# A graph attention kernel: transposed rows of x from DRAM, and another order of the row statistics and norms

## The chip, the cores and the metric

One Trainium2 chip, of which the kernel uses one core. The metric is the time of one execution in microseconds (us) on the device. TensorE (PE) multiplies and transposes, VectorE (DVE) and ScalarE (ACT) work elementwise, GpSimd (POOL) issues the indirect gathers here, and SyncE (SP) issues most other transfers. The engines run side by side and wait for each other through semaphores.

## The reference, cut to what matters

x has 3125 rows of 256 values. There are 50000 edges (src, dst), sorted by dst, and the rows' own loops come on top.

```python
xn = layernorm(x)                              # no gain, no bias
h  = (xn @ W + b).reshape(n, 8, 32)            # 8 heads
e  = leaky_relu(sum(h * a_src)[src] + sum(h * a_trg)[trg]); e = exp(e - max(e))
gat = segment_sum(h[src] * (e / segment_sum(e, trg)[trg]), trg)
mix = hyperbolic_mixing(xn)                    # log map of xn onto the ball, qkv, batch norm,
                                               # linear attention, output product
x  = x + gat + mix
x  = x + experts(layernorm(x))                 # 8 dense experts of three layers, softmax gates
```

The log map multiplies each row of xn by a scale that depends on the row's norm alone. The batch norm of the mixing needs the mean and the covariance of all rows after this scale.

## The kernel before, in words

The 3125 rows are 25 tiles of 128 (the last has 53 rows). Every engine has its own program, written out by hand in the order in which it runs; semaphores join them. The stages, by the profile's time:

1. *Loads and first pass* (to 46.9 us). SyncE loads x in three parts of 8 tiles and a tail (line 373 and 375), then the targets dst, the edge lists and some weights. TensorE folds the layer norm's mean and the heads' vectors a_src and a_trg into the projection's weights `wx`. Then it alternates `turn` (two transposes of a tile of x, line 833) and `project` (line 840: the turned tile times `wx`, 272 columns); six turns run ahead of the projections (`AHEAD`). ScalarE copies each turned tile from PSUM to `FM` (line 535). VectorE takes the row statistics (line 1200), narrows the targets to 16 bits (line 1211), works out 1/std, and writes each projected row scaled by 1/std, plus a bias, to `ACC` (line 1252). ScalarE does the same for the target heads (`targets_part`, line 539). SyncE stores each written tile to a table in DRAM (line 405). The narrowed targets go out to DRAM ahead of the first of these stores, and behind the store of tile 11 (`TARGETS_IN`) two loads bring them back, spread over the partitions (line 409).
2. *Scales and norms.* Between its writes VectorE works out the scales of the log map: `row_norms` behind tile 5, `ball_ratio` behind 7, `small_norms` behind 9, `row_scales` behind 11. From tile 13 on (`EARLY_NORMS`) ScalarE scales a tile of x in place (`norm1`, line 547) beside each projected one; the other 12 follow in the second pass.
3. *Gathers.* GpSimd waits until all 25 stores have landed and then issues indirect gathers of the table's rows (line 494): the edges come in 33 groups (`NG`) of 12 chunks (`EC`) of 128 edges, one gather per chunk, into five buffers (`SLOTS`). Groups 0, 1 and 2 come at once; group 3 waits for the covariance (`cov_mm`); from group 5 on a group waits for the messages of group g - 2, and stops at chunk 5 until TensorE has looked up the targets of the next group and at chunk 9 until TensorE's `u_rows` of that round is done.
4. *Second pass* (to 113.9 us). TensorE turns all 25 scaled tiles again; ScalarE copies them to `FM`, VectorE subtracts the mean of the first tile from the rows, and TensorE sums the covariance over the tiles (line 875). Its first matmuls (line 855 and 857) are that mean, behind the first norm.
5. *Main loop* (to 705 us). Each round takes one group of edges (scores, exponentials, messages on VectorE at line 1425, sums by TensorE at line 919) and one tile of the mixing (TensorE lines 954, 965 and 972; ScalarE lines 601 to 626). ScalarE's copy of line 626 waits for TensorE's transposes of `out_features`.
6. *Experts* (to the end at 1145.4 us), where TensorE is busy nearly all of the time.

Of the kernel before, what the change touches and what calls it, by code (L numbers as in the profile page):

```python
# [58 lines left out]
AHEAD = 6  # L59
TURNED = 8  # L60
ROOT_AT = 5
LOG_AT = 7
TARGETS_IN = 11
EARLY_NORMS = 13
# [70 lines left out]
def program(nc, a, out):  # L135
    with ExitStack() as ctx:
# [163 lines left out]
        for names_ in (  # L300
            "x_pad x_last wa_in w_in b_in w_mix w_ffn edge_fill edges idn ablk_zero consts",
# [15 lines left out]
        x_part = [sem(f"x_part{i}") for i in range((NT - 1) // XT)]  # L317
        gath = [sem(f"gath{i}") for i in range(SLOTS)]
# [49 lines left out]
        def _(sp):  # L368
# [96 lines left out]
        def _(pool):  # L465
            g = nc.gpsimd
            chain = Chain(pool, s["gchain"])
            g.memset(x_in[:, NT - 1, 0:F], 0.0).then_inc(s["x_pad"], 1)
            g.memset(ablk[:, :, :], 0.0).then_inc(s["ablk_zero"], 1)
# [12 lines left out]
            def gather(grp):  # L482
                slot, t, paced = grp % SLOTS, grp - LEAD - MIX0, grp >= SLOTS
# [5 lines left out]
                for c in range(CHUNKS[grp]):  # L489
                    if paced and c == 5:  # L490
                        need(pool, s["hte_ready"], grp - LEAD + 2)
                    if paced and c == 9 and t < NT:
                        pool.wait_ge(s["u_mm"], 3 * t + 3)
# [3 lines left out]
                    ).then_inc(gath[slot], 16)  # L497
            pool.wait_ge(s["edges"], 16 * 6)
# [9 lines left out]
        def _(act):  # L508
# [23 lines left out]
            def turned(n):  # L532
                t = n % NT
                act.wait_ge(s["tr_done"], n + 1)
                A.copy(FM[:, :, t * P:(t + 1) * P], turn_bank(n)[:, 0:F].rearrange("p (k n) -> p k n", k=KC)).then_inc(s["fs_ready"], 1)
# [5 lines left out]
            def inverse_root(y, v, count):  # L541
                act.wait_ge(s["rsq_in"], count)
                chain.link(A.activation(nd["fsq"], v, ACT.Ln))
                A.activation(y, nd["fsq"], ACT.Exp, scale=-0.5).then_inc(s["rsq_out"], 1)
# [108 lines left out]
            act.wait_ge(s["rsq_in"], 4)  # L653
# [4 lines left out]
            for g in range(NG):  # L658
# [16 lines left out]
                if g == NA + MIX0 + 1:  # L675
                    act.wait_ge(s["rsq_in"], 5)
# [4 lines left out]
                if g == NT + MIX0:  # L681
                    act.wait_ge(s["rsq_in"], 6)
# [123 lines left out]
        def _(pe):  # L806
# [16 lines left out]
            def turn(n):  # L823
                t = n % NT
                if n >= NT:
                    pe.wait_ge(s["xs_ready"], t + 1)
                elif t == NT - 1:
                    pe.wait_ge(s["x_last"], 16)
                elif t % XT == 0:
                    pe.wait_ge(x_part[t // XT], 16)  # L830
                need(pe, s["fs_ready"], n - 1)
                for c in range(KC):
                    ins = T.transpose(turn_bank(n)[:, c * P:(c + 1) * P], x_in[:, t, c * P:(c + 1) * P], ident[:, :])  # L833
# [25 lines left out]
            for t in range(TURNED):  # L859
                turn(NT + t)  # L860
# [121 lines left out]
            for t in range(TURNED, NT):  # L982
                turn(NT + t)
# [8 lines left out]
            pe.wait_ge(s["fs_ready"], 2 * NT)  # L992
# [173 lines left out]
        def _(dve):  # L1166
# [9 lines left out]
            def mean_and_variance():  # L1176

                mean, var, d = mv[:, :, 0], mv[:, :, 1], nd["t2"]
                V.tensor_tensor(d, stats[:, :, 1], stats[:, :, 4], ALU.subtract)
                V.tensor_tensor(mean, stats[:, :, 1], stats[:, :, 4], ALU.add)  # L1180
                link(V.tensor_tensor(var, stats[:, :, 2], stats[:, :, 5], ALU.add))
# [27 lines left out]
            V.tensor_scalar(nd["t1"], var, LN_EPS, None, ALU.add).then_inc(s["rsq_in"], 1)  # L1209
# [11 lines left out]
            def ball_ratio():  # L1221
                dve.wait_ge(s["rsq_out"], 2)
# [17 lines left out]
            def row_scales():  # L1240
                f0, t1, series = nd["f0"], nd["t1"], nd["rs"]
                dve.wait_ge(s["rsq_out"], 3)
# [11 lines left out]
            def largest():  # L1254
                link(V.tensor_reduce(rng_i[:, 4:5], dst_rows, AX.X, ALU.max))
# [28 lines left out]
            link(V.scalar_tensor_tensor(out=exr[:, :, :], in0=exr[:, :, :], scalar=SLOPE, in1=exr[:, :, :], op0=ALU.mult, op1=ALU.max))  # L1284
# [577 lines left out]
```

## Time and profile before

| | us |
|---|---|
| median of 3 runs | 1147.33 (1146.57 to 1148.36) |
| profiled execution | 1147.32 |
| its span on the core | 1145.4 |
| TensorE busy | 939.8 (82%), 4984 matmuls and transposes |
| VectorE busy | 802.6 (70%) |
| ScalarE busy | 585.8 (51%) |
| GpSimd busy | 379.3 (33%), of it 391 gathers 376.6 |

A time in the trace is counted from the span's start. A busy share is the mean over stages that differ much, so what an edit is worth has to be read from the stage in which it lies. In a bracket such as [6.92 <-remote], the engine was idle for so many us before the instruction, and what follows the arrow ended that; "remote", and "another core or an unknown queue" in the chain of waits, mean that the profile found no instruction that ended just then. "issue" is time in which the engine waited for nothing that the profile shows. PEclk is the granted clock of TensorE, 1.00 being full speed.

### The profile page before, as it was taken

To read this page: it belongs to the slowest core of one execution; us is meant where nothing else is said; L and a number is where in the kernel's file an instruction comes from. 1 tells how busy PE (TensorE), PEld (TensorE's weight loads), DVE (VectorE), ACT (ScalarE), POOL (GpSimd) and SP (SyncE) were. 2 spreads that over 40 slices of the span, in tenths; PEclk is the share of its full clock that TensorE was granted. 3 is DMA by queue.
4 is the path that set the end of the run, shared out by engine and by line. 5 is a ranking of instruction groups with operands and counts; after the bars stand their busy time and mean duration, and the time that the engine had idled before them with its cause. 6 is when DMAs were issued, how large, how long until landed. Compare 5 with 4: busy or idle time off the path is not lost.

```text
span 1145.4 us, 14669 instructions
## 1 busy us (share of the span) xinstructions
PE 939.8 (82%) x4984; PEld 812.3 (71%) x4984; DVE 802.6 (70%) x1517; ACT 585.8 (51%) x1206; POOL 379.3 (33%) x408
## 2 busy tenths in 40 slices
PE   6926468977779787798777366899999999999998
PEld 5615457766667666676656245789889888898987
DVE  6713758776677676877768667878656577777777
ACT  4701015644446444464552435576765666666664
POOL 0271714656666676666656710000000000000000
PEclk9867779888899898998889677999999999999999
DMA  7441403434444344343445610120000000000003
GB/s 246 142 109 32 129 29 103 116 108 114 121 111 116 106 123 114 110 119 105 123 114 146 179 46 18 29 67 2 1 29 1 28 16 14 28 1 1 1 19 94
DMA packets 50361, 89.00 MB, mean 78 GB/s; under 512 B 9732, under 2 KB 33336, under 8 KB 50267
## 3 DMA queue, kind: packets, MB, share of 16 engines
q0 software_dynamic: 18768, 52.88, 16.9%
q1 hardware_dynamic: 30780, 34.66, 9.5%
q8 instruction: 51, 0.84, 0.3%
q14 instruction: 43, 0.35, 0.1%
q10 hardware_dynamic: 719, 0.27, 0.1%
HBM read 81.10 MB, written 6.68 MB: 77 GB/s over the span
## 4 chain that ended last, share of the span: by engine, by line
PE 51%; another core or an unknown queue 17%; ACT 16%; DVE 8%; issue 7%; DMA 0%; DVEq 0%; ACTq 0%
PE bank L1046 8%; PE bank L1048 8%; PE bank L1047 8%; PE bank L965 4%; PE bank L919 4%; ACT junk L601 3%; PE bank L1110 2%; PE bank L1113 2%; PE bank L954 2%; PE bank L840 2%; PE bank L875 1%; PE bank L833 1%; ACT TT L620 1%; PE bank L972 1%
## 5 line engine op out<-in xcount | busy, mean ns | idle before, releaser
L494 POOL DMA_INDIRECT G<-projected_rows,src_l x391 | 376.6, 963 | 286.7 <-issue 123.6
L744 ACT ACTIVATE hid<-bank,faff 128x512 f32<-128x512 f32 (+2 forms) x224 | 157.8, 723 | 113.0 <-PE bank L1048 111.2
L919 PE MATMUL bank<-G,oh 128*128 128x264 f32 x782 | 190.0, 400 | 29.3 <-issue 20.1
L919 PEld LDWEIGHTS bank<-G,oh 128*128 128x128 f32 x782 | 153.7, 198 | 58.1 <-issue 21.2
L1425 DVE TENSOR_TENSOR G<-G,bank 128x3072 f32<-128x3072 f32 (+1 forms) x33 | 109.1, 3306 | 0.0
L626 ACT COPY feat_rows<-bank 128x256 f32<-128x256 f32 x25 | 9.3, 373 | 181.2 <-remote 168.3
L1719 DVE TENSOR_TENSOR hil<-hid,hil 128x1024 fp32r<-128x1024 f32 (+2 forms) x56 | 60.8, 1086 | 48.1 <-ACT hil L752 48.1
L1046 PE MATMUL bank<-frh,ew 128*128 128x512 f32 (+3 forms) x228 | 84.6, 371 | 4.4 <-DVE frl L1694 4.4
L1047 PE MATMUL bank<-frl,ew 128*128 128x512 f32 (+3 forms) x228 | 83.3, 365 | 0.0
L1048 PE MATMUL bank<-frh,ew 128*128 128x512 f32 (+3 forms) x228 | 83.2, 365 | 0.0
L1046 PE MATMUL bank<-hil,ew 128*128 128x512 f32 (+2 forms) x224 | 81.6, 364 | 0.0
L972 PE MATMUL bank<-ip,U 128*128 128x128 f32 x100 | 21.7, 357 | 72.5 <-ACT feat_rows L626 71.9
L1048 PE MATMUL bank<-hil,ew 128*128 128x512 f32 (+2 forms) x224 | 81.2, 362 | 0.0
L1047 PE MATMUL bank<-hil,ew 128*128 128x512 f32 (+2 forms) x224 | 81.1, 362 | 0.0
L954 PE MATMUL bank<-feat_rows,wqkv 128*128 128x256 f32 (+1 forms) x312 | 73.2, 378 | 4.3 <-DVE baff L1526 2.8
L954 PEld LDWEIGHTS bank<-feat_rows,wqkv 128*128 128x128 f32 x312 | 59.0, 194 | 13.3 <-DVE baff L1526 2.9
L972 PEld LDWEIGHTS bank<-ip,U 128*128 128x128 f32 x100 | 14.4, 180 | 76.1 <-issue 76.1
L1739 DVE SCALAR_TENSOR_TENSOR feat_rows<-bank,gate,feat_rows 128x256 f32<-128x256 f32 (+1 forms) x117 | 56.6, 484 | 4.2
L1402 DVE TENSOR_TENSOR oh<-key,bank 128x1536 f32<-128x1536 f32 (+1 forms) x33 | 56.9, 1725 | 2.2 <-ACT bank L588 2.2
L1738 DVE SCALAR_TENSOR_TENSOR feat_rows<-bank,gate,feat_rows 128x256 f32<-128x256 f32 (+1 forms) x117 | 55.7, 476 | 0.0
L752 ACT CAST hil<-hid 128x1024 fp32r<-128x1024 f32 (+2 forms) x56 | 52.7, 941 | 4.7
L1719 DVE TENSOR_TENSOR even<-hid,even 128x1024 fp32r<-128x1024 f32 (+2 forms) x28 | 30.5, 1090 | 31.8 <-ACT even L752 31.7
(344 smaller groups left out, 2148.3 us busy)
## 6 DMA issues: line engine op xcount, KB each, us to landing
dstb<-targets SPq DMA_DIRECT2D x32, 384.0 KB, 5.4
G<-projected_rows,src_l POOLq DMA_INDIRECT x391
projected_rows<-sums SPq DMA_DIRECT2D x25, 132.0 KB, 2.2
x_in<-in_x SPq DMA_DIRECT2D x3, 1024.0 KB, 9.5
out<-feat_rows SPq DMA_DIRECT2D x23, 128.0 KB, 2.2
U<-in_x SPq DMA_DIRECT2D x4, 512.0 KB
TT<-in_W SPq DMA_DIRECT2D x8, 256.0 KB
wqkv<-in_W SPq DMA_DIRECT2D x8, 256.0 KB
```

What stands on the lines that cost most here:

```text
L494: g.indirect_dma_start(out=G[slot][:, c, :], out_offset=None, in_=table[:, :], in_offset=bass.IndirectOffsetOnAxis(ap=src_l[:, grp, c:c + ...
L744: A.activation(hid[layer][:, m, 0:cols], bank[2 * layer + m][:, 0:cols], ACT.Relu, bias=faff[:, 2 * layer + 1, j:j + 1], scale=faff[:, 2 * ...
L919: ins = T.matmul(b_seg[g % 2][:, 0:ROW], oh[g % 2][:, c, :], G[g % SLOTS][:, c, :], start=(c == 0), stop=(c == ch - 1))
L954: ins = T.matmul(b_z[:, i * 256:i * 256 + cols], wqkv[:, k, c * P:(c + 1) * P], FM[:, k, start:start + cols], start=(k == 0), stop=(k == K ...
L1046: T.matmul(out_, lh, rh, start=(k == 0), stop=False)
L1047: T.matmul(out_, lh, rl, start=False, stop=False)
L1048: return T.matmul(out_, ll, rh, start=False, stop=(k == KC - 1))
L1402: return V.tensor_tensor(out_, keys[:, :, None].broadcast_to([P, ch, P]), b_seg[par][:, ROWC:ROWC + P][:, None, :].broadcast_to([P, ch, P] ...
L1425: V.tensor_tensor(m3, m3, exps(par, ch)[:, :, :, None].broadcast_to([P, ch, H, DH]), ALU.mult).then_inc(s["msg_ready"], 1)
L1719: V.tensor_tensor(hidl[layer][par][:, :, 0:cols], hid[layer][:, :, 0:cols], hidh[layer][par][:, :, 0:cols].bitcast(F32), ALU.subtract).the ...
L1738: link(V.scalar_tensor_tensor(out=m, in0=high, scalar=gate[0:rows, t, e:e + 1], in1=m, op0=ALU.mult, op1=ALU.add))
L1739: ins = V.scalar_tensor_tensor(out=m, in0=low_, scalar=gate[0:rows, t, e:e + 1], in1=m, op0=ALU.mult, op1=ALU.add)
```

## The change

- *Loads.* The host lays out x a second time, transposed (`xT`). SyncE loads it into `FM` in three parts of 8, 8 and 9 tiles, each right behind the same part of x. GpSimd zeroes `FM` behind the last row. The 25 turns of the first pass and ScalarE's copies of them are gone, and `project` waits for the loads.
- *Banks.* The projection has eight PSUM banks instead of six, since the turns need none; the second pass turns into banks 6 and 7 as before.
- *Row statistics.* They are taken in three parts, each with its own mean and variance, root on ScalarE and one Newton step: the first ahead of the projected tiles, the second behind tile 3 (root finished behind 5), the third behind tile 10 (behind 12).
- *Scales and norms.* All of `row_norms`, `ball_ratio`, `small_norms` and `row_scales` stand behind the last projected tile, with the work on the heads between the first and the second. The norms start behind them; two run ahead of the turns (`LEADING`).
- *Targets.* GpSimd narrows them instead of VectorE. They go out to DRAM ahead of the store of tile 16, and the two loads come behind the store of tile 20 instead of 11.
- *Gathers.* The stops at chunk 5 and 9 begin with group 10 instead of group 5 (`settled`).

The counts that ScalarE and VectorE wait for are renumbered to fit; these lines, and the semaphores' declarations, are left out here.

```diff
-AHEAD = 6
+AHEAD = 8
+ROW_PARTS = [(0, 8), (8, 16), (16, NT)]
 TURNED = 8
-ROOT_AT = 5
-LOG_AT = 7
-TARGETS_IN = 11
-EARLY_NORMS = 13
+LEADING = 2
+STATS_AT = {3: 1, 10: 2}
+ROOTS_AT = {5: 1, 12: 2}
+TARGETS_IN = 20
...
-        def turn_bank(n):
-            return bank[n % 2] if n < NT else bank[6 + (n - NT) % 2]
+        def turn_bank(t):
+            return bank[6 + t % 2]
         def project_bank(t):
-            return bank[2 + t % AHEAD]
+            return bank[t % AHEAD]
 # SyncE
-            for part, t in zip(x_part, range(0, NT - 1, XT)):
-                sp.dma_start(x_in[:, t:t + XT, 0:F], a["x"][t * P:(t + XT) * P, :].rearrange("(t p) f -> p t f", p=P)).then_inc(part, 16)
-            sp.wait_ge(s["x_pad"], 1)
-            sp.dma_start(x_in[0:LASTN, NT - 1, 0:F], a["x"][full:N, :]).then_inc(s["x_last"], 16)
+            for i, (lo, hi) in enumerate(ROW_PARTS):
+                rows = a["x"][lo * P:(lo + XT) * P, :].rearrange("(t p) f -> p t f", p=P)
+                sp.dma_start(x_in[:, lo:lo + XT, 0:F], rows).then_inc(x_part[i], 16)
+                if hi == NT:
+                    sp.wait_ge(s["x_pad"], 1)
+                    sp.dma_start(x_in[0:LASTN, NT - 1, 0:F], a["x"][full:N, :]).then_inc(s["x_last"], 16)
+                cols_ = slice(lo * P, min(hi * P, N))
+                sp.dma_start(FM[:, :, cols_], a["xT"].rearrange("(k p) n -> p k n", p=P)[:, :, cols_]).then_inc(xt_part[i], 16)
...
-            sp.wait_ge(s["d16_ready"], 1)
-            sp.dma_start(dst16.rearrange("(g e) -> g e", e=EG), d16).then_inc(s["d16_out"], 16)
             for t in range(NT):
+                if t == TARGETS_IN - 4:
+                    sp.wait_ge(s["d16_ready"], 1)
+                    sp.dma_start(dst16.rearrange("(g e) -> g e", e=EG), d16).then_inc(s["d16_out"], 16)
 # GpSimd
+            g.memset(FM[:, :, N:NPAD], 0.0).then_inc(s["xt_pad"], 1)
...
-                slot, t, paced = grp % SLOTS, grp - LEAD - MIX0, grp >= SLOTS
+                slot, t, paced, settled = grp % SLOTS, grp - LEAD - MIX0, grp >= SLOTS, grp >= 2 * SLOTS
...
-                    if paced and c == 5:
+                    if settled and c == 5:
                         need(pool, s["hte_ready"], grp - LEAD + 2)
-                    if paced and c == 9 and t < NT:
+                    if settled and c == 9 and t < NT:
                         pool.wait_ge(s["u_mm"], 3 * t + 3)
...
+            pool.wait_ge(s["dst_in"], 48)
+            g.tensor_copy(d16, dst_rows).then_inc(s["d16_ready"], 1)
             pool.wait_ge(s["edges"], 16 * 6)
             pool.wait_ge(s["tout"], 16 * NT)
 # ScalarE
-            for t in range(2 * AHEAD - 2):
-                turned(t)
-            inverse_root(nd["rstd"], nd["t1"], 1)
-            for t in range(2 * AHEAD - 2, 2 * AHEAD):
-                turned(t)
+            inverse_root(nd["rstd"], nd["t1"], 1, slice(*ROW_PARTS[0]))
             for t in range(NT):
                 targets_part(t)
-                if AHEAD - 1 <= t < NT - AHEAD - 1:
-                    turned(t + AHEAD + 1)
-                if t == ROOT_AT:
-                    inverse_root(nd["n"], nd["n2"], 2)
-                if t == LOG_AT + 2:
-                    act.wait_ge(s["rsq_in"], 3)
-                    A.activation(nd["t1"], nd["t0"], ACT.Ln).then_inc(s["rsq_out"], 1)
-                if t == EARLY_NORMS:
-                    act.wait_ge(s["rows_in"], 1)
-                if t >= EARLY_NORMS:
-                    norm1(t - EARLY_NORMS)
+                if t in STATS_AT:
+                    inverse_root(nd["rstd"], nd["t1"], STATS_AT[t] + 1, slice(*ROW_PARTS[STATS_AT[t]]))
+            inverse_root(nd["n"], nd["n2"], 4)
+            act.wait_ge(s["rsq_in"], 5)
+            A.activation(nd["t1"], nd["t0"], ACT.Ln).then_inc(s["rsq_out"], 1)
+            act.wait_ge(s["rows_in"], 1)
+            for t in range(LEADING):
+                norm1(t)
             for t in range(NT):
-                if t + NT - EARLY_NORMS < NT:
-                    norm1(t + NT - EARLY_NORMS)
-                turned(NT + t)
+                if t + LEADING < NT:
+                    norm1(t + LEADING)
+                turned(t)
 # TensorE
             def project(t):
-                pe.wait_ge(s["fs_ready"], t + 1)
+                for i, (lo, hi) in enumerate(ROW_PARTS):
+                    if t == lo:
+                        pe.wait_ge(xt_part[i], 16)
...
-            for t in range(AHEAD):
-                turn(t)
             pe.wait_ge(s["wx_ready"], 3)
             for t in range(NT):
                 project(t)
-                if t + AHEAD < NT:
-                    turn(t + AHEAD)
 # VectorE
-            for n, part in enumerate(x_part):
-                dve.wait_ge(part, 16)
-                for j in range(XT):
-                    row_stats(n * XT + j)
-            dve.wait_ge(s["x_last"], 16)
-            link(row_stats(NT - 1))
-            mean_and_variance()
...
-            dve.wait_ge(s["dst_in"], 48)
-            V.tensor_copy(d16, dst_rows).then_inc(s["d16_ready"], 1)
-            dve.wait_ge(s["rsq_out"], 1)
-            newton(nd["rstd"], nd["t1"], nd["t0"])
+            def part_stats(i):
+                lo, hi = ROW_PARTS[i]
+                dve.wait_ge(x_part[i], 16)
+                for t in range(lo, hi):
+                    if t == NT - 1:
+                        dve.wait_ge(s["x_last"], 16)
+                    ins = row_stats(t)
+                link(ins)
+                mean_and_variance(slice(lo, hi))
+                V.tensor_scalar(nd["t1"][:, lo:hi], mv[:, lo:hi, 1], LN_EPS, None, ALU.add).then_inc(s["rsq_in"], 1)
+            def part_roots(i):
+                tiles = slice(*ROW_PARTS[i])
+                dve.wait_ge(s["rsq_out"], i + 1)
+                newton(nd["rstd"][:, tiles], nd["t1"][:, tiles], nd["t0"][:, tiles])
...
-            between = {ROOT_AT: row_norms, LOG_AT: ball_ratio, 9: small_norms, 11: row_scales}
+            part_stats(0)
+            part_roots(0)
             for t in range(NT):
                 project(t)
-                if t in between:
-                    between[t]()
+                if t in STATS_AT:
+                    part_stats(STATS_AT[t])
+                if t in ROOTS_AT:
+                    part_roots(ROOTS_AT[t])
+            row_norms()
...
             link(V.scalar_tensor_tensor(out=exr[:, :, :], in0=exr[:, :, :], scalar=SLOPE, in1=exr[:, :, :], op0=ALU.mult, op1=ALU.max))
+            ball_ratio()
+            small_norms()
+            row_scales()
             largest()
 # host layout
-        "WT": g("L0_gnn_W").T, ...
+        "xT": g("x").T, "WT": g("L0_gnn_W").T, ...
```

## Rows read from the trace of the kernel before

**Rows 1.** Stages of the span: engines' busy us (count), PEclk, DMA share, GB/s.

```profile
46.90:113.90 67.00, 33.31 (x162) 26.80 (x161) 24.66 (x76) 13.93 (x37) 34.45 (x36) 0.64 0.27 73
```

**Rows 2.** Chain of waits, 10 to 50 us: start, length, what.

```profile
15.06 1.52 PE bank L840 x4
...
37.10 0.92 PE bank L840 x4
...
43.78 0.50 DVE sums L1252
...
44.64 0.70 PE bank L855 x2
```

**Rows 3.** Target loads, all row stores (ns min/median/max, first and last start), first gather.

```profile
32.25 0.95 SPq L409 DMA_DIRECT2D dstb<-targets  x2
...
L405 SPq DMA_DIRECT2D projected_rows<-sums x25: 319/341/2065, 22.6 to 44.3; - x25
...
46.91 1.11 POOL L494 DMA_INDIRECT G<-projected_rows,src_l  x1 [43.71 <-DMA projected_rows<-sums]
```

**Rows 4.** Timeline, 58 to 114 us: in brackets the idle time before.

```profile
65.33 0.37 ACT L535 COPY feat_rows<-bank 128x256 f32<-128x256 f32 x1 [6.92 <-remote]
...
91.07 0.95 POOL L494 DMA_INDIRECT G<-projected_rows,src_l  x1 [0.30 <-issue]
...
94.03 0.37 ACT L535 COPY feat_rows<-bank 128x256 f32<-128x256 f32 x1 [15.03 <-remote]
...
97.57 0.65 ACT L535 COPY feat_rows<-bank 128x256 f32<-128x256 f32 x2 [3.17 <-remote]
...
113.83 0.38 ACT L576 COPY oh<-bank 128x257 f32<-128x257 f32 x1 [5.93 <-PE bank L875]
```

**Rows 5.** Chain of waits during the second run of gathers.

```profile
133.78 0.16 PE bank L894
...
145.69 0.17 PE bank L896
```

**Rows 6.** Chain of waits in three rounds of the main loop.

```profile
193.26 7.46 another core or an unknown queue
...
228.21 8.57 another core or an unknown queue
...
247.90 6.39 another core or an unknown queue
```

**Rows 7.** Stage of the loads, columns as in the first group.

```profile
10.00:20.00 10.00, 9.93 (x45) 7.83 (x46) 8.59 (x29) 3.69 (x12) 0.00 (x0) 1.00 1.09 327
```

**Rows 8.** Timeline, 8 to 20 us.

```profile
8.14 2.70 DVE L1200 BATCH_NORM_STATS2 stats<-x_in 128x6 f32<-128x256 f32 x8
...
11.94 0.18 ACT L530 COPY oh<-bank 128x16 f32<-128x16 f32 x1
...
14.78 3.04 DVE L1200 BATCH_NORM_STATS2 stats<-x_in 128x6 f32<-128x256 f32 x9 [0.85 <-DMA x_in<-in_x]
...
19.02 0.94 DVE L1211 CAST ohT<-U 33x1536 int16<-33x1536 int32 x1
```

**Rows 9.** VectorE's small blocks: length of the stretch, busy us (count).

```profile
17.80:19.12 1.32, 1.18 (x10) 1.00 1.09 341
24.40:25.28 0.88, 0.78 (x6) 1.00 0.83 280
25.95:28.26 2.31, 2.00 (x12) 1.00 0.50 175
28.95:30.87 1.92, 1.63 (x10) 1.00 0.43 145
31.69:32.98 1.29, 1.12 (x8) 1.00 0.51 170
44.60:46.88 2.28, 2.12 (x7) 1.00 0.18 63
```

**Rows 10.** GpSimd's pause in the main loop.

```profile
183.62 0.95 POOL L494 DMA_INDIRECT G<-projected_rows,src_l  x1 [8.50 <-PE bank L908]
```

More of the change, by code:

```diff
@@ L300, in program @@
         for names_ in (
-            "x_pad x_last wa_in w_in b_in w_mix w_ffn edge_fill edges idn ablk_zero consts",
+            "x_pad x_last xt_pad wa_in w_in b_in w_mix w_ffn edge_fill edges idn ablk_zero consts",
             "vchain achain gchain rsq_in rsq_out",
@@ L317, in program @@
         x_part = [sem(f"x_part{i}") for i in range((NT - 1) // XT)]
+        xt_part = [sem(f"xt_part{i}") for i in range(len(ROW_PARTS))]
         gath = [sem(f"gath{i}") for i in range(SLOTS)]
@@ L530, in _, with turned @@
             A.copy(hbias[:, F:HW], b_z[:, 64:64 + 2 * H]).then_inc(s["wx_ready"], 1)
[L532 to L535, printed above, removed]
+            def turned(t):
+                act.wait_ge(s["tr_done"], t + 1)
+                A.copy(FM[:, :, t * P:(t + 1) * P], turn_bank(t)[:, 0:F].rearrange("p (k n) -> p k n", k=KC)).then_inc(s["fs_ready"], 1)
             def targets_part(t):
@@ L539, in targets_part, with inverse_root @@
                 A.activation(hst[:, t, :], project_bank(t)[:, F:HW], ACT.Identity, scale=nd["rstd"][:, t:t + 1]).then_inc(s["hst_done"], 1)
-            def inverse_root(y, v, count):
+            def inverse_root(y, v, count, tiles=slice(0, NT)):
                 act.wait_ge(s["rsq_in"], count)
-                chain.link(A.activation(nd["fsq"], v, ACT.Ln))
-                A.activation(y, nd["fsq"], ACT.Exp, scale=-0.5).then_inc(s["rsq_out"], 1)
+                chain.link(A.activation(nd["fsq"][:, tiles], v[:, tiles], ACT.Ln))
+                A.activation(y[:, tiles], nd["fsq"][:, tiles], ACT.Exp, scale=-0.5).then_inc(s["rsq_out"], 1)
@@ L652, in _ @@
             exponentials(1)
-            act.wait_ge(s["rsq_in"], 4)
+            act.wait_ge(s["rsq_in"], 6)
             chain.link(A.activation(tiny[:, 12:18], tiny[:, 6:12], ACT.Ln))
@@ L675, in _ @@
                 if g == NA + MIX0 + 1:
-                    act.wait_ge(s["rsq_in"], 5)
+                    act.wait_ge(s["rsq_in"], 7)
                     scale_in(slice(0, NA))
@@ L681, in _ @@
                 if g == NT + MIX0:
-                    act.wait_ge(s["rsq_in"], 6)
+                    act.wait_ge(s["rsq_in"], 8)
                     scale_in(slice(NA, NT))
@@ L821, in _, with turn @@
             ins.then_inc(s["wa_mm"], 1)
[L823 to L831, printed above, removed]
+            def turn(t):
+                pe.wait_ge(s["xs_ready"], t + 1)
+                need(pe, s["fs_ready"], t - 1)
                 for c in range(KC):
-                    ins = T.transpose(turn_bank(n)[:, c * P:(c + 1) * P], x_in[:, t, c * P:(c + 1) * P], ident[:, :])
+                    ins = T.transpose(turn_bank(t)[:, c * P:(c + 1) * P], x_in[:, t, c * P:(c + 1) * P], ident[:, :])
                 ins.then_inc(s["tr_done"], 1)
             def project(t):
-                pe.wait_ge(s["fs_ready"], t + 1)
+                for i, (lo, hi) in enumerate(ROW_PARTS):
+                    if t == lo:
+                        pe.wait_ge(xt_part[i], 16)
+                if t == NT - 1:
+                    pe.wait_ge(s["xt_pad"], 1)
                 need(pe, s["hst_done"], t - AHEAD + 1)
@@ L859, in _ @@
             for t in range(TURNED):
-                turn(NT + t)
+                turn(t)
             pe.wait_ge(s["cm_in"], 1)
@@ L982, in _ @@
             for t in range(TURNED, NT):
-                turn(NT + t)
+                turn(t)
                 covariance(range(t - TURNED, t - TURNED + 1))
@@ L991, in _ @@
             more_targets(1)
-            pe.wait_ge(s["fs_ready"], 2 * NT)
+            pe.wait_ge(s["fs_ready"], NT)
             sums(0)
@@ L1174, in newton, with mean_and_variance @@
                 link(V.tensor_tensor(y, y, tmp, ALU.mult))
[L1176 to L1181, printed above, removed]
+            def mean_and_variance(tiles):
+                mean, var, d, st = mv[:, tiles, 0], mv[:, tiles, 1], nd["t2"][:, tiles], stats[:, tiles, :]
+                V.tensor_tensor(d, st[:, :, 1], st[:, :, 4], ALU.subtract)
+                V.tensor_tensor(mean, st[:, :, 1], st[:, :, 4], ALU.add)
+                link(V.tensor_tensor(var, st[:, :, 2], st[:, :, 5], ALU.add))
                 V.tensor_tensor(d, d, d, ALU.mult)
@@ L1221, in ball_ratio @@
             def ball_ratio():
-                dve.wait_ge(s["rsq_out"], 2)
+                dve.wait_ge(s["rsq_out"], 4)
                 newton(nd["n"], nd["n2"], nd["t0"])
@@ L1241, in row_scales @@
                 f0, t1, series = nd["f0"], nd["t1"], nd["rs"]
-                dve.wait_ge(s["rsq_out"], 3)
+                dve.wait_ge(s["rsq_out"], 5)
                 link(V.scalar_tensor_tensor(out=f0, in0=t1, scalar=0.5, in1=nd["n"], op0=ALU.mult, op1=ALU.mult))
@@ L1254, in largest @@
             def largest():
+                dve.wait_ge(s["dst_in"], 48)
                 link(V.tensor_reduce(rng_i[:, 4:5], dst_rows, AX.X, ALU.max))
@@ L1296, in shift @@
                 for t in tiles:
-                    dve.wait_ge(s["tr_done"], NT + t + 1)
+                    dve.wait_ge(s["tr_done"], t + 1)
                     V.tensor_tensor(x_in[:, t, 0:F], x_in[:, t, 0:F], b_o[:, 0:F], ALU.subtract).then_inc(s["shifted"], 1)
@@ L1468, in _ @@
             shift(range(CUT, NT))
-            dve.wait_ge(s["fs_ready"], 2 * NT)
+            dve.wait_ge(s["fs_ready"], NT)
             for i in range(2):
@@ L1521, in _ @@
             V.tensor_copy(baff[:, 0, :], tiny[:, 6:12]).then_inc(s["rsq_in"], 1)
-            dve.wait_ge(s["rsq_out"], 4)
+            dve.wait_ge(s["rsq_out"], 6)
             newton(tiny[:, 18:24], tiny[:, 6:12], tiny[:, 12:18])
@@ L1611, in _ @@
                 if g == NA + MIX0 + 2:
-                    dve.wait_ge(s["rsq_out"], 5)
+                    dve.wait_ge(s["rsq_out"], 7)
                     scale_out(slice(0, NA))
@@ L1621, in _ @@
                     V.sem_inc(s["faff_in"], 1)
-                    dve.wait_ge(s["rsq_out"], 6)
+                    dve.wait_ge(s["rsq_out"], 8)
                     scale_out(slice(NA, NT))
@@ L1635, in _ @@
                 if g == NT + MIX0 + 2:
-                    dve.wait_ge(s["rsq_out"], 7)
+                    dve.wait_ge(s["rsq_out"], 9)
                     newton(nd["ff"], nd["t0"], nd["t1"])
@@ L1835, in _layout @@
         "dst_l": g("dst")[:whole].reshape(NG - 1, EC, P).transpose(2, 0, 1),
-        "WT": g("L0_gnn_W").T, "b": g("L0_gnn_b"), "bcol": g("L0_gnn_b").reshape(KC, P).T,
+        "xT": g("x").T, "WT": g("L0_gnn_W").T, "b": g("L0_gnn_b"), "bcol": g("L0_gnn_b").reshape(KC, P).T,
         "acol": np.concatenate([g("L0_gnn_a_src").reshape(KC, P).T, g("L0_gnn_a_trg").reshape(KC, P).T], axis=1),
```

2 lines of the change are left out of this document (1 added, 1 removed).

## The prediction, made before the change was run

> **What bounds the kernel now.** I read the stages first, then the chain of waits, then the queues. The prologue splits in two: up to 46.9 us the rows of x are loaded, turned and projected; from 46.9 to 113.9 they are normed, turned again and summed into the covariance, and there TensorE is busy for only half of the time at a granted clock of 0.64 [rows 1]. In the first part the reader is to see TensorE on the chain without a break: 0.92 us for a projected tile, the next tile's turn, and so on, until the last of 25 rows is written at 44.28 [rows 2]. The row stores follow on SP's queue, and the first gather starts at 46.91, 2.6 us behind that write. A store waits if transfers are queued ahead of it: the one that SP issued at 33.80, right behind the two target loads, took 2.07 us to issue, six times the median [rows 3].
>
> The second part is odd. TensorE turns and sums normally until 58.4; then ScalarE, which copies what TensorE turned, waits 6.9 and up to 15.0 us for single answers, although the transposes stand in the trace as issued long before. The answers come freely again after 97.6; the last of the first 36 gathers ended at 92.0, and the covariance ends at 113.8 [rows 4]. The same is seen during the next 24 gathers, where TensorE takes 11.9 us for five tiny matmuls and their five weight loads, about one instruction per gather [rows 5], and in the rounds of the main loop [rows 6]. So while GpSimd issues gathers for more than some ten us, TensorE's results are late. What the change moves is worth what it moves of this stretch.
>
> **The loads.** 3.2 MB of transposed x come beside 3.2 MB of x. At the 327 GB/s of the second ten us [rows 7] that is 9.8 us more. VectorE waited for the third part of x until 14.8 [rows 8]; its transposed third should be in by 14.8 + 9.8 = 24.6. TensorE asks for the first part at 12.1, when the folded weights are copied [rows 8], and for the third (tile 16) at 28.4 by the sum below. So I cost the loads at nothing; the cover is 3.8 us at the third part, and beyond it every us late is a us on the path.
>
> The Trainium skill (DMA: Bandwidth & Descriptors, Specifications) states about 358 GB/s of HBM per core; by it the transposed rows would cost an estimated 8.9 us of transfer, and the sum would not change. The trace's 327 GB/s lies below that figure.
>
> **The projection.** Removed: 25 turns (50 transposes, 25 copies on ScalarE, and the waits on them). What stays is 25 times 0.92 us. The first tile took 1.52 us, the rate that I take until about 16 [rows 2]; so 12.1 to 16.1 gives 2.6 tiles, the other 22.4 take 20.6: 36.7, and the last write on VectorE 0.5 more: 37.2. VectorE has to keep up: from 8.1 it does 25 row statistics of 0.34 us [rows 8], 25 writes of 0.5 [rows 2], three times the small statistics (1.3 [rows 9]) and three times a root of about 0.9 (four of the ten operations of the ball ratio's 2.3 us [rows 9]): 8.1 + 8.5 + 12.5 + 6.6 = 35.7. That is close under TensorE's 37.2; I take 37.4, 6.9 us before the 44.28 of now.
>
> **The row stores.** The narrowed targets now go out ahead of store 16, and the two target loads wait for that behind store 20 (before: 11). If VectorE lags behind TensorE after the third statistics, tile 15 is written near 33.5 and the targets are out at 33.8; landing takes 2.3, as from the last store now (44.3 and 0.34 of issue) to the first gather: 36.1. The two loads cost 0.95 of issue and the four stores behind them once 2.07 and three times 0.34 [rows 3]: 40.1, and 2.3 to the gather: 42.4. If VectorE does not lag, tile 20 comes at 33.5, the loads are out at 34.5, and the last store goes right behind tile 24: 40.1. I take 41.5, between them: 5.4 us earlier than now, bounds 4.5 and 6.8. GpSimd's narrowing waits for the targets' load, which is behind x in the queue (some 25), and has until 33.5; VectorE's took 0.94 [rows 8]. Nothing is queued behind it on GpSimd but the gathers.
>
> The Trainium skill (GPSIMD Engine Reference, Performance versus the Vector engine) puts GpSimd at about half of VectorE's speed on elementwise work; by it the cast is an estimated 2 us, which the same cover hides. No row of this kernel shows it.
>
> **The second pass starts later.** The norms' scales were worked out between projected tiles, and 13 norms ran beside the last of them. That cover is gone. Behind the last tile VectorE now does, one after the other, the row norms 0.9, the heads 2.3, the ball ratio 2.3, the small norms 1.9 and the scales 1.3 us [rows 9], 8.7 together; ScalarE's roots lie beside the heads and the small norms. 37.4 + 8.7 = 46.1; with a norm, priced like ScalarE's copy of 0.37 [rows 4] and a little more, the pass's first matmul (44.64 now [rows 2]) comes at 46.7, 2.1 us later. So the gathers start 5.4 us earlier and the second pass 2.1 us later.
>
> **How the stretch of late answers moves.** The 36 gathers need 45.1 us (46.91 to 92.02): 41.5 + 45.1 = 86.6, and the answers are free again 5.6 later, as now: 92.2 (now 97.6). From there the rest took 16.2 [rows 4]. What is unknown is how much of the pass is done before the answers turn late: 13.8 us of it now (44.64 to 58.4). Bounds: if they turn late 11.5 us behind the first gather whatever TensorE did, that is at 53.0, 6.3 us into the pass; 7.5 are left over, and the covariance ends at 92.2 + 16.2 + 7.5 = 115.9, 2.1 later than now. If they turn late after as many TensorE instructions as now, only what ran ahead of the first gather (44.64 to 46.91, 2.3 us) is left over: 110.7, 3.1 earlier. The pace of one instruction per gather [rows 5] speaks for a count of instructions rather than a time, so I take a point near the second: 111.2, 2.6 us earlier. Everything behind the covariance (the next gathers, the variances, the loop) hangs on it and moves along.
>
> **The pauses.** Groups 5 to 9 no longer stop at chunks 5 and 9 until TensorE's results are there. Gain: at most the one long pause of 8.5 us [rows 10], if the loop goes by the gathers. Loss: an unbroken run of 12 gathers leaves ScalarE waiting 7.5 and 8.6 us, one broken after four 6.4 [rows 6]; 1.6 more in five rounds is 8. I take a gain of 1 us, near the middle.
>
> **Sum.** 2.6 + 1 = 3.6 on the profiled execution's 1147.32 (span 1145.4 and 1.9 around it), which is the median of the runs to 0.01: 1143.7. Within 0.2%, about what a measurement of this kernel can tell from no change, is 1145.0 to 1149.6.
>
> **The rivals.** *The lead is kept whole* (0.15): late answers need TensorE's instructions, it idles from 36.7 to 46.7, and so fewer of them fall into the gathers; 5.4 us of earlier gathers and half of the 8.5 us pause: 1137.7. The count speaks for it, the price of unbroken runs against it. *Nothing is gained* (0.20): either the loads bind, since both copies of x share one queue with everything behind them (the transposed third at 33 instead of 24.6, and the gathers at 46 again), or the answers turn late by time and the second pass gives the lead back: 1147 to 1149. *Slower* (0.20): the unbroken gathers of groups 5 to 9. In the first five rounds of the loop, from 168 on, each answer of TensorE comes behind 12 gathers, 1.6 us later each, 8 together, against 2.6 gained: 1152.7. It decides from 0.5 us a round. Against it: the round behind a broken run is no shorter as a rule (ScalarE's waits end at 200.7, 236.8 and 254.3: 36.1 us for two rounds, 17.5 for the next [rows 6]).
>
> **Chances.** The forecast has 0.45, with a range of its own of 1140 to 1146.5. A tenth of it is within 0.2%; of the case without a gain a quarter lies above: faster 0.15 + 0.41 = 0.56, same 0.04 + 0.15 = 0.19, slower 0.20 + 0.05 = 0.25. The range reaches from a little below the first rival's time to just short of the slower one's: 1136 to 1151.5.
>
> **What the changed profile would show.** No turns before the projection, its 25 tiles at 0.92 us from 12.1 to about 37; no idle time of TensorE for the transposed parts; the first gather at 41.5; a gap of TensorE of some 10 us before the second pass, whose first matmul is at 46.7; free answers from 92, the covariance done at 111. Groups 5 to 9 in runs of 12, and ScalarE's waits in these rounds at 7 to 8 us. The prediction is wrong if the gather does not come 4 us earlier, if the covariance ends after 114, or if the first five rounds of the loop differ by more than 2 us each from 18.

## The result: slower by 1.5%, with the profile after

The changed kernel takes 1165.81 us (median of 9 runs, 1153.29 to 1169.6), the kernel before 1147.51 (10 runs, 1144.13 to 1150.73): ratio 1.0147, 95% interval 1.0114 to 1.018. The profiled execution took 1166.11 with a span of 1164.0, 18.6 more than the span before. The forecast was 1143.7, with 1136 to 1151.5 as its range: wrong in sign and in size.

First, where in the span the 18.6 us arise. VectorE's message instruction marks each round of the main loop. These rows of the timeline (start, length, engine, line, operation) are the messages of groups 2, 10 and 32, in the kernel before:

```profile
164.77 3.35 DVE L1425 TENSOR_TENSOR G<-G,bank 128x3072 f32<-128x3072 f32 x1
...
302.62 3.35 DVE L1425 TENSOR_TENSOR G<-G,bank 128x3072 f32<-128x3072 f32 x1
...
678.79 2.01 DVE L1425 TENSOR_TENSOR G<-G,bank 128x1792 f32<-128x1792 f32 x1
```

and the same in the changed kernel:

```profile
165.73 3.35 DVE L1434 TENSOR_TENSOR G<-G,bank 128x3072 f32<-128x3072 f32 x1
...
324.88 3.35 DVE L1434 TENSOR_TENSOR G<-G,bank 128x3072 f32<-128x3072 f32 x1
...
697.72 2.01 DVE L1434 TENSOR_TENSOR G<-G,bank 128x1792 f32<-128x1792 f32 x1
```

Up to group 2, with all the new prologue, the change costs 1.0 us. From group 2 to group 10 it costs 159.15 - 137.85 = 21.3. Behind that 3.3 come back up to group 32, and the rest, the experts above all, takes the same time (-0.3). So nearly all of the loss lies in the rounds whose gathers lost their stops.

**The loop.** GpSimd's timeline from 200 to 260 us, only the gathers that did not follow their forerunner at once, and the last ones before them:

```profile
208.14 0.94 POOL L502 DMA_INDIRECT G<-projected_rows,src_l  x1 [2.98 <-DVEq L1473]
...
224.81 0.94 POOL L502 DMA_INDIRECT G<-projected_rows,src_l  x1 [1.67 <-DVE G L1434]
...
238.56 0.95 POOL L502 DMA_INDIRECT G<-projected_rows,src_l  x1 [0.30 <-issue]
256.94 0.95 POOL L502 DMA_INDIRECT G<-projected_rows,src_l  x1 [17.43 <-DVE G L1434]
```

and ScalarE's waits for TensorE in the same stretch:

```profile
229.46 0.37 ACT L628 COPY feat_rows<-bank 128x256 f32<-128x256 f32 x1 [11.54 <-remote]
233.01 1.02 ACT L622 ACTIVATE TT<-bank,baff 128x256 f32<-128x256 f32 x2 [3.18 <-remote]
...
242.20 0.58 ACT L594 COPY oT<-bank 128x512 f32<-128x512 f32 x1 [8.17 <-remote]
```

Without stops, groups 5 and 6 are still parted from the next by gaps of 5.7 and 3.0 us, in which GpSimd waits for VectorE. Groups 7 and 8 run together: 24 gathers in 31 us, from 208.1 to 239.5, with one gap of 1.67. In them one round waits 11.5, 3.2 and 8.2 us for TensorE, 22.9 together, where a round of before waited some 6 to 9 [rows 6]. The messages of that round come 32 us behind those of the round before (220.7 and 252.8), and for them GpSimd then stands still for 17.4 us. Gathers and rounds no longer overlap; they take turns. It happens again, more weakly, behind the next 17 gathers, which run unbroken from 256.9 to 278.1 (messages at 266.8 and 292.6).

**The front.** The chain of waits up to the last projected row, and the second pass's first matmul from the timeline, answer to [rows 2]:

```profile
11.81 25.34 PE bank L840 x100
...
37.18 0.49 DVE sums L1253
```

```profile
46.78 1.19 PE L851 MATMUL bank<-x_in,avg 128*128 128x256 f32 x2 [9.63 <-ACT x_in L556]
```

The stores and the first gather answer to [rows 3]. First the timeline of the target loads, the last four stores and the gather, then, from the view of the stores' line, how long a store took from issue to landing:

```profile
38.51 0.95 SPq L416 DMA_DIRECT2D dstb<-targets  x2
...
39.51 1.94 SPq L412 DMA_DIRECT2D projected_rows<-sums  x4
...
46.65 1.13 POOL L502 DMA_INDIRECT G<-projected_rows,src_l  x1 [19.20 <-DMA projected_rows<-sums]
```

```profile
DMA to landing us min/median/max: 2.1/2.3/4.8
```

and from the same view, of the five stores from 38 us on alone (one ahead of the loads, four behind):

```profile
DMA to landing us min/median/max: 2.2/4.5/4.8
```

The rows are written 6.6 us earlier than before, all stores are issued by 41.45, and yet the gather starts at 46.65, where it started before: 5.2 us behind the last issue instead of 2.3. The stage table (columns as in [rows 1]), and the timeline's rows for the free answers and the covariance's end, which answer to [rows 4]:

```profile
46.60:115.20 68.60, 35.88 (x173) 29.07 (x173) 24.43 (x76) 20.62 (x51) 34.25 (x36) 0.65 0.26 71
```

```profile
97.20 0.37 ACT L544 COPY feat_rows<-bank 128x256 f32<-128x256 f32 x1 [6.83 <-remote]
...
115.27 0.38 ACT L578 COPY oh<-bank 128x257 f32<-128x257 f32 x1 [5.79 <-PE bank L871]
```

TensorE is busy for half of this stretch at a mean granted clock of 0.65 (0.64 before), and the covariance ends 1.4 us later than before.

### The profile page after: what moved, and what is told of

Same layout as the page of the kernel before. It is cut to its first block, busy times and chain, and to the rows that moved or that the text cites. A ratio compares the mean times of both kernels' runs of the same rounds, so it can differ in the third digit from the quotient of the medians.

```text
span 1164.0 us, 14558 instructions
## 1 busy us (share of the span) xinstructions
PE 948.4 (81%) x4934; PEld 817.1 (70%) x4934; DVE 805.3 (69%) x1540; ACT 579.6 (50%) x1185; POOL 379.3 (33%) x410
## 4 chain that ended last, share of the span: by engine, by line
PE 48%; another core or an unknown queue 17%; ACT 15%; DVE 10%; issue 8%; DMA 0%; DVEq 0%; ACTq 0%
PE bank L1042 8%; PE bank L1044 8%; PE bank L1043 8%; PE bank L961 4%; PE bank L915 3%; ACT junk L603 3%; PE bank L840 2%; PE bank L1106 2%; PE bank L1109 2%; PE bank L950 2%; PE bank L871 1%; PE bank L968 1%; ACT U L612 1%; ACT TT L622 1%
## 5 line engine op out<-in xcount | busy, mean ns | idle before, releaser
L915 PE MATMUL bank<-G,oh 128*128 128x264 f32 x782 | 192.8, 404 | 26.5 <-issue 20.0
L950 PE MATMUL bank<-feat_rows,wqkv 128*128 128x256 f32 (+1 forms) x312 | 76.8, 391 | 11.4 <-ACT TT_odd L622 6.6
## 6 DMA issues: line engine op xcount, KB each, us to landing
x_in<-in_x SPq DMA_DIRECT2D x3, 1024.0 KB, 11.6
```

The lines of the kernel that those rows point to most:

```text
L915: ins = T.matmul(b_seg[g % 2][:, 0:ROW], oh[g % 2][:, c, :], G[g % SLOTS][:, c, :], start=(c == 0), stop=(c == ch - 1))
L950: ins = T.matmul(b_z[:, i * 256:i * 256 + cols], wqkv[:, k, c * P:(c + 1) * P], FM[:, k, start:start + cols], start=(k == 0), stop=(k == K ...
```

## The experiments

Three chips were used, on which the kernel before took 1146.5 (experiments 1 to 4), 1153.7 (5 to 7) and 1153.7 us (8 and 9), so ratios to it on the same chip are compared, with their 95% intervals. The covariance's end is the start of ScalarE's copy of it, 113.83 before.

**1. The stops put back in the changed kernel.**

```diff
-slot, t, paced, settled = grp % SLOTS, grp - LEAD - MIX0, grp >= SLOTS, grp >= 2 * SLOTS
+slot, t, paced, settled = grp % SLOTS, grp - LEAD - MIX0, grp >= SLOTS, grp >= SLOTS
```

> The changed kernel with the stops at chunks 5 and 9 from group 5 on, as before the change; everything else as changed. Theory A (the loss is the missing stops of groups 5 to 9: between the messages of groups 4 and 10 the changed kernel lost some 18 us): the first 155 us stay as in the changed kernel (first gather 46.6, covariance done near 115), the rounds of the loop take 17.7 us again, total 1147 to 1151 us. Theory B (the loss comes from the later second pass and the other order ahead of the loop, which puts the rounds out of step with the gathers): 1160 us or more.

Measured: 1148.13, ratio 1.0013 (1.0000 to 1.0026). First gather at 46.4, covariance at 114.64. The loss is gone with this one line; all the rest of the change costs 1.5 us (0 to 3 by the interval). This is theory A.

**2. The stops taken from the kernel before, and nothing else.**

```diff
-slot, t, paced = grp % SLOTS, grp - LEAD - MIX0, grp >= SLOTS
+slot, t, paced, settled = grp % SLOTS, grp - LEAD - MIX0, grp >= SLOTS, grp >= 2 * SLOTS
...
-if paced and c == 5:
+if settled and c == 5:
...
-if paced and c == 9 and t < NT:
+if settled and c == 9 and t < NT:
```

> The kernel before the change with one edit: the stops at chunks 5 and 9 begin with group 10 instead of group 5. Theory A (the stops are the loss): slower by 13 to 20 us, 1160 to 1167, with two rounds of 25 us or more among the groups 5 to 9. Theory B (the order ahead of the loop is the loss): 1146 to 1149.

Measured: 1164.84, ratio 1.0169 (1.0124 to 1.0215): the whole loss without any of the new front, in two rounds of 32 and 33 us (messages at 200.2 and 232.5, 246.2 and 279.5). The stretches with long waits are those of groups 6 and 7, 24 gathers with one gap of 1.64 us (187.7 to 219.0), and of groups 8 and 9, 24 with no gap at all (236.6 to 266.6). ScalarE's timeline:

```profile
212.70 0.37 ACT L626 COPY feat_rows<-bank 128x256 f32<-128x256 f32 x1 [15.31 <-remote]
...
221.88 0.59 ACT L592 COPY oT<-bank 128x512 f32<-128x512 f32 x1 [8.81 <-remote]
...
259.31 0.58 ACT L592 COPY oT<-bank 128x512 f32<-128x512 f32 x1 [14.36 <-remote]
```

**3. Experiment 1 with the target loads behind the last store.**

```diff
-TARGETS_IN = 20
+TARGETS_IN = NT - 1
...
-if t == TARGETS_IN - 4:
+if t == 16:
```

> As the run with the stops put back, and the two target loads are issued behind the last row store instead of behind that of tile 20. Theory A (the first gather stood at 46.6 because the last four stores landed behind the two loads, 4.8 us instead of the median 2.3): last store issued by 38.5 to 39, first gather at 41 to 42. Rival (the stores are late for the traffic of the loads of x and the weights): still 45 or later. For the time: if TensorE's answers turn late after a count of its instructions, the covariance ends near 111 and the total is 1143 to 1146; if they turn late some 10 us behind the first gather whatever TensorE did, the covariance ends at 114 to 116 and the total is 1147 to 1151.

Measured: 1145.76, ratio 0.9995 (0.9982 to 1.0007). The same views as above:

```profile
35.72 4.65 SPq L412 DMA_DIRECT2D projected_rows<-sums  x9
40.41 0.95 SPq L416 DMA_DIRECT2D dstb<-targets  x2
...
42.68 1.13 POOL L502 DMA_INDIRECT G<-projected_rows,src_l  x1 [15.65 <-DMA projected_rows<-sums]
...
112.50 0.38 ACT L578 COPY oh<-bank 128x257 f32<-128x257 f32 x1 [5.80 <-PE bank L871]
```

```profile
DMA to landing us min/median/max: 1.9/2.2/3.3
```

The last store is issued by 40.4, a little earlier than with the loads ahead of it, and the gather follows 2.3 behind: 42.7 instead of 46.4. So the late gather was the two loads' work: the stores landed behind them. The last store was still issued later than expected (40.4, not 39), since SP began with the stores only at 26.45, behind all the loads and weights. Of the 4.2 us that the gather comes earlier than before, 1.3 are left at the covariance, and in the time nothing that can be told from no change. Of the two cases expected, the time (1143 to 1146) is that of a count of TensorE's instructions, but the covariance's 112.5 lies between them (near 111, and 114 to 116), so neither is shown by it; the onset of the late answers decides (last section).

**4. The first 60 gathers broken every nine,** on top of experiment 3 (group 3's own wait for the covariance stays).

```diff
+EARLY_STOPS = {9: ("tr_done", 10), 18: ("cov_mm", 1), 27: ("var_mm", 1), 36: ("seg_ready", 2), 45: ("u_mm", 3), 54: ("u_mm", 6)}
...
+if EC * grp + c in EARLY_STOPS:
+    name, count = EARLY_STOPS[EC * grp + c]
+    pool.wait_ge(s[name], count)
```

> As the run with the target loads last, and GpSimd's first 60 gathers, unbroken runs of 36 and 24 until now, are broken every 9 gathers by a wait for TensorE: at 9 until ten tiles of the second pass are turned, at 18 until the covariance is summed, at 27 until the variances are done, at 36, 45 and 54 until sums and products of the first rounds are done. Theory A (TensorE's answers are late because gathers run unbroken, and are free behind a pause): the second pass runs at some 0.9 us a tile, covariance done before 90, variances before 115 (now 154), total 1105 to 1130. Rival (TensorE is held by something else in this stretch, and the gathers only coincide): covariance still done near 110, and the gathers pushed back by the stops, total 1150 to 1165.

Measured: 1132.92, ratio 0.9881 (0.9851 to 0.991). The covariance ends 27 us earlier than before:

```profile
86.40 0.37 ACT L582 COPY oh<-bank 128x257 f32<-128x257 f32 x1 [5.80 <-PE bank L875]
```

The mechanism of theory A is shown, its total was put too low (1105 to 1130): half of the 27 us are lost again further on. GpSimd stood still from 72.0 to 86.6, and behind the stop at 54, which fell together with those of group 5, 27 gathers ran unbroken from 153.8 to 187.4, and the chain of waits has one wait of 21.9 us there, from 169.9.

**5. No stops in groups 5 to 9, but a pause without a wait for TensorE.**

```diff
+PAUSE = 12
...
+if paced and not settled and c == 5:
+    for i in range(PAUSE):
+        chain.link(g.memset(avg[:, :], 1.0 / P))
```

> The changed kernel with no stop in groups 5 to 9, but with a pause of some 2.5 us on GpSimd at chunk 5 of each of these groups: 12 memsets of a tile that nobody reads any more. Theory C (what the stops gave was the break in the run of gathers: behind a break of some 2.5 us TensorE's answers come freely): most of the loss is gone, 1148 to 1153 us, no round of 25 us or more. Theory D (what counts is that GpSimd waited for TensorE, so that the gathers could not run ahead of the rounds): 1158 us or more, with rounds of 25 us or more as in the changed kernel.

Measured: 1154.79, ratio 0.999 (0.9959 to 1.002). GpSimd's timeline shows one of the five pauses; from the gather ahead of it to the one behind, none is issued for some 3.4 us, more than was planned:

```profile
216.00 3.12 POOL L501 MEMSET avg<- 128x128 f32 x12
219.39 0.95 POOL L506 DMA_INDIRECT G<-projected_rows,src_l  x1 [0.27 <-POOL avg L501]
```

In the ratio the loss is gone, although GpSimd waits for nothing there. What the stops gave was the break in the run of gathers, not an order between GpSimd and TensorE: theory C. The median in us lies above the expected 1153, because this chip's kernel before took 1153.7. The ten executions spread from 1145.6 to 1159.6, and the profiled one is among the slowest (1159.5): in it groups 2 to 10 take 143.7 us (messages at 165.8 and 309.5), where the kernel before took 137.9 and the changed one 159.2, and one round (256.2 to 281.0) is still 24.9 us long. So in that execution some 6 of the 21 us are left, and the cause of that round is open.

**6. One of the two stops put back,** that at chunk 5.

```diff
-if settled and c == 5:
+if paced and c == 5:
```

> The changed kernel with the stop at chunk 5 put back for groups 5 to 9, and not the one at chunk 9. Theory C (breaks in the run count): one stop a group breaks the run of 24 and more gathers into runs of at most 12, so nearly all is back: 1147 to 1153 us. Theory D (GpSimd must be held to TensorE's place in the round, and the stop at chunk 9 is the later of the two): half of the loss or more stays, 1156 us or more.

Measured: 1151.9, ratio 0.9961 (0.9935 to 0.9987). One break a group is enough, in line with theory C; it is no slower than both stops (1.0013 on another chip), and here a little faster than the kernel before.

**7. The early stops with less idle time,** and without group 3's own wait for the covariance.

```diff
+EARLY_STOPS = {9: ("tr_done", 10), 18: ("tr_done", 20), 27: ("cov_mm", 1), 36: ("var_mm", 1), 45: ("seg_ready", 2), 54: ("u_mm", 3)}
...
-elif grp == 3:
-    pool.wait_ge(s["cov_mm"], 1)
```

> As the run with the early stops, and GpSimd idles less in them: at 18 it waits for 20 turned tiles instead of the whole covariance (it stood still from 72.0 to 86.6 there), at 27 for the covariance, at 36 for the variances, at 45 for the second group's sums, at 54 for the first round's products; the stop at 54 no longer coincides with those of group 5, behind which 27 gathers ran unbroken and ScalarE waited 21.9 us. If the start of the loop is set by the gathers: group 5 is in by 165 instead of 176, total 1118 to 1128 us. If the rounds' own work sets it by now (messages of group 3 at 148.6 with all their gathers there): 1130 to 1136, no gain over the first version.

Measured: 1126.12 (1117.1 to 1128.42), ratio 0.9762 (0.9736 to 0.9788), 2.4% faster than the kernel before. The stage table of the second pass and of the way to the loop, and the covariance's end:

```profile
42.60:112.00 69.40, 53.94 (x274) 41.78 (x274) 44.32 (x115) 22.36 (x56) 34.71 (x37) 0.80 0.31 84
112.00:167.70 55.70, 41.45 (x204) 33.53 (x204) 37.55 (x71) 20.07 (x51) 34.17 (x36) 0.85 0.42 114
```

```profile
90.84 0.38 ACT L580 COPY oh<-bank 128x257 f32<-128x257 f32 x1 [8.22 <-PE bank L873]
```

In a stretch about as long as that of [rows 1], and with as many gathers, TensorE is busy for 54 us with 274 matmuls and transposes, instead of 33 with 162. The last gather of group 5 ends at 167.7, 24 us earlier than before (192.1), nearest to the first of the two cases expected (165).

**8. The same stops in the kernel before,** counted from the second pass's first turn.

```diff
+EARLY_STOPS = {9: ("tr_done", NT + 10), 18: ("tr_done", NT + 20), 27: ("cov_mm", 1), 36: ("var_mm", 1), 45: ("seg_ready", 2), 54: ("u_mm", 3)}
...
-elif grp == 3:
-    pool.wait_ge(s["cov_mm"], 1)
```

> The kernel before the change with the second version of the early stops and nothing else (its transposes of the first pass are counted too, so the stops wait for 10 and 20 turned tiles of the second pass). Its first gather comes 4 us later than with the changed front and the target loads last, its second pass 3 us earlier. If the gain of the early stops has nothing to do with the change, it gives most of it here too: 0.977 to 0.985 of the time before, the changed front being worth 3 to 4 us of gathers, 0.3%. If the earlier first gather was what made the stops pay: 0.99 or more.

Measured: 1128.52, ratio 0.9794 (0.9776 to 0.9812). Nearly all of the gain has nothing to do with the change. Beside experiment 7, which has the changed front with its target loads last, the difference is 0.9794 - 0.9762 = 0.3%, about what 4 us of earlier gathers are worth; but the two intervals overlap, and the stops did not fall alike: here the one at 9 was passed without a stop, and 18 gathers ran from 46.0 to 68.5. What the front gives is not shown by this.

**9. Experiment 7 with the stop at chunk 9 left out in all groups.**

```diff
-if settled and c == 9 and t < NT:
-    pool.wait_ge(s["u_mm"], 3 * t + 3)
```

> As the second version of the early stops, and no group stops at chunk 9 any more: one stop a group, at chunk 5. In groups 5 to 9 alone this was no slower (0.996 beside 1.001). If a round is set by 12 gathers and one free stretch for TensorE (15.0 and 2.7 us), the second stop of some rounds is saved: 0.96 to 0.974 of the time before. If the second stop is what keeps TensorE's answers ahead in the later rounds: 0.98 or more.

Measured: 1125.51, ratio 0.9759 (0.9732 to 0.9786). Neither of the two cases: the second stop costs nothing and gives nothing that can be seen. With one stop a group left, GpSimd stands still in it for 2.5 to 3.9 us (its timeline from 160 to 400 us), and a round still takes 12 gathers and one such break.

## Why the prediction was wrong, step by step

- *The loads cost nothing.* Right for TensorE, which projects in one piece from 11.81 to 37.15 with no wait for the transposed parts; what they did to the stores is told below. The second ten us moved 375 GB/s, where the 327 of before had been taken.
- *The projection.* Right: last row written at 37.67 (37.4 forecast). GpSimd's cast took 1.46 us where VectorE's took 0.94; it was done at 27.45, in time. The Trainium skill (GPSIMD Engine Reference, Performance versus the Vector engine) has 1.96 times VectorE's time for an elementwise add of two inputs; here, in a cast, which has one input, it was 1.55 times.
- *The row stores.* Wrong in one term: "landing takes 2.3, as from the last store now (44.3 and 0.34 of issue) to the first gather". That row was of a store with no loads right ahead of it. The issue of the last store was mis-sized by little (41.45, forecast 40.1): SP began with the stores at 26.9 instead of 22.6, behind the loads and weights, and needed 0.45 us for one (median) instead of 0.34. From its issue to the gather it took 5.2, and the 41.5 forecast for the gather became 46.65. The prediction had counted the target loads' price on SP's issue, and not on the landing of what is queued behind them, though the median landing of such a load stood in the profile of the kernel before (5.4 us). Experiment 3 shows it by moving the loads. On this the Trainium skill (DMA: Bandwidth & Descriptors, Queues, rings and completion order) says that each DMA engine consumes the descriptors of a ring in their order; the trace agrees, with a longest landing of 4.8 us (median 4.5 of the last five stores) behind the loads, and a longest of 3.3 without them ahead.
- *The second pass.* Right: first matmul at 46.78 (46.7 forecast).
- *The stretch of late answers.* Its start was missed with the gather, and the onset goes by time rather than by count (last section); the rest follows the forecast. The gathers end at 91.55 and the answers are free at 97.2, 5.6 behind, as forecast; from there it takes 18.1 (forecast 19.0: 16.2 and 2.8 left over). With the gather at 42.68, where the forecast's sum would give 112.4, the covariance ended at 112.50 (experiment 3). That this fits is in part luck. The 2.8 us left over came from leaning towards a count of instructions; with the onset that experiment 3 shows, 7.1 us into the pass, the prediction's bound for an onset by time leaves 13.8 - 7.1 = 6.7 over and gives 116.3. So more of the pass was done within the stretch than that bound allows.
- *The pauses.* This is the step that failed and decided: "Loss: an unbroken run of 12 gathers leaves ScalarE waiting 7.5 and 8.6 us, one broken after four 6.4; 1.6 more in five rounds is 8. I take a gain of 1 us, near the middle." Measured: a loss of 19.4 us alone (1.69% in experiment 2), concentrated in two rounds. The rival *slower* named the mechanism, and its price was taken from runs of 12. But once the stops are gone, a group soon has no break at its end either, for the next group's buffer and messages are ready: the gaps there shrink to 1.7 us or to none, and 24 gathers run as one. Rows that showed such runs were in the prologue, 24 and 36 long, with TensorE at one instruction per gather [rows 5] and waits of 15 us [rows 4]; the prediction used them for the second pass alone. The argument against the rival, that rounds behind a broken run were no shorter, compared breaks with breaks. The loop before has such a run as well, which was overlooked: at its end group 31 passes its stop at chunk 5 without a wait, 24 gathers run unbroken from 629.8 to 660.0, and VectorE waits 11.6 us for TensorE's sums (timeline of the kernel before), between messages 22 us apart (649.1 and 671.1):

```profile
663.99 0.49 DVE L1431 SCALAR_TENSOR_TENSOR sums<-bank,above,sums 128x264 f32 x1 [11.58 <-remote]
```

- *The sum.* The front gave +1.5 (0 to 3, experiment 1) instead of -2.6, the stops +19.4 (14 to 25, experiment 2) instead of -1; together +20.9, beside +16.9 (13 to 21) for the whole change.

Not settled: why gathers hold up TensorE's answers, whether in what GpSimd does to issue them or in the transfers themselves. That GpSimd is busy is not it by itself: in experiment 5 it worked on memsets for 3.1 us, and they served as the break. The runs show when it happens, and that breaks of some 2.5 to 3.9 us without a new gather end it (one long round of experiment 5 stays unexplained), while 24 gathers parted by a gap of 1.6 or 1.7 us went with rounds of 32.

## What to carry to other kernels

Before taking a wait out, write down how long the run behind it becomes, over the end of the loop's own unit too, and price that length from the stage that has such a run, even if it is another stage. When a transfer is moved, price it on what lands behind it in its queue, not only on its issue. Where one engine's long run delays another's answers, short breaks in the run, put where the other engine has work to finish, can be worth far more than an earlier start of the run: here 2.1% (experiment 8), where gathers 4.2 us earlier gave nothing that could be told from no change (experiment 3).

## What the runs showed of the hardware that was not expected

TensorE's answers turned late at about the same time behind the start of an unbroken run of gathers, though the second pass began 2.3 us ahead of the first gather before and 0.1 behind it now: ScalarE's first long wait began 11.5 us behind the first gather before [rows 3, 4], and 10.5 in the changed kernel (at 57.1):

```profile
61.47 0.37 ACT L544 COPY feat_rows<-bank 128x256 f32<-128x256 f32 x1 [4.33 <-PE bank L829]
```

Experiment 3 is the sharper test, as its first gather (42.68) comes 5.7 us ahead of the second pass (48.41). There ScalarE's first wait that no instruction ended began at 55.5:

```profile
57.43 0.37 ACT L544 COPY feat_rows<-bank 128x256 f32<-128x256 f32 x1 [1.95 <-remote]
```

That is 12.8 us behind the first gather, but only 7.1 into the pass, where it was 13.8 before; since the first gather TensorE had begun 22 matmuls and transposes, and 38 before. So the count of TensorE's instructions, towards which the prediction leaned, does not set this onset. What a run then costs grows faster than its length: with at most 12 gathers between breaks ScalarE waited some 5 to 9 us a round, with 24 in one run 22 to 23 (22.9 in the changed kernel, 14.4 and 7.9 in experiment 2). In the main loop of the kernel before, 12 gathers of 1.25 us and a break of 2.7 us make 17.7, and from group 10 to group 30 the last gathers ended every 17.8 us (283.1 to 638.7). This fits a loop that goes by GpSimd's gathers and one break a group, as does experiment 9.
